# State-space steps: B row and decay factors in two bank pairs that change roles, every fourth product with the C row on GpSimd, D product two steps later

**Trace summary.** How to read it: one execution, slowest core, us unless ns; L and a number is a source line. 1 busy time by engine, 2 the same in 40 slices (tenths; PEclk the granted TensorE clock), 3 DMA queues, 4 the chain that set the end, 5 groups by cost and what they waited for, 6 DMA issues and landing times.

```text
span 4387.7 us, 62994 instructions
## 1 busy us (share of the span) xinstructions
PE 3848.2 (88%) x22576; PEld 1859.8 (42%) x22576; DVE 2977.0 (68%) x7850; ACT 2361.9 (54%) x4061; POOL 1222.8 (28%) x1835
## 2 busy tenths in 40 slices
PE   8899969999889989998886778998988999969999
PEld 5222335555422235555542234555554334433343
DVE  4899565777589967777437984666666873278732
ACT  3477743666457765665446543444453773327732
POOL 1100022433310013333023652111113333433334
PEclk8799978999879998999988998999997999979999
DMA  1100002222020012221000000000011100011000
GB/s 56 25 20 16 15 35 77 58 58 60 22 60 16 16 54 58 58 60 38 12 5 0 0 9 9 9 9 17 9 40 27 27 13 1 31 26 25 16 0 10
DMA packets 57936, 120.46 MB, mean 27 GB/s; under 512 B 17140, under 2 KB 17140, under 8 KB 56344
## 3 DMA queue, kind: packets, MB, share of 16 engines
q1 hardware_dynamic: 56472, 114.87, 9.8%
q10 hardware_dynamic: 1152, 1.57, 0.2%
HBM read 40.88 MB, written 1.05 MB: 10 GB/s over the span
## 4 chain that ended last, share of the span: by engine, by line
PE 54%; DVE 27%; ACT 7%; POOL 4%; issue 4%; SPq 2%; DMA 1%; ACTq 0%; POOLq 0%; DVEq 0%
PE PS L512 31%; DVE SM L1275 7%; PE PS L1185 7%; PE PS L1137 5%; DVE AR L2555 3%; PE PS L2751 3%; DVE AR L516 2%; PE PS L1167 2%; PE PS L539 1%; ACT PS L2499 1%; POOL SV L609 1%; DVE AR L597 1%; SPq L2090 1%; DVE AR L1986 1%; PE PS L1897 1%
## 5 line engine op out<-in xcount | busy, mean ns | idle before, releaser
L512 PE MATMUL PS<-AR,WS 128*128 128x512 f32 (+1 forms) x2112 | 1046.2, 634 | 76.9 <-DVE AR L516 30.6
L1237 ACT ACTIVATE AR<-PS 128x1024 f32<-128x1024 f32 (+3 forms) x896 | 788.9, 931 | 204.1 <-PE PS L1167 198.8
L1275 DVE TENSOR_REDUCE SM<-PS 128x1 f32<-128x512 f32 x1280 | 803.5, 683 | 72.2 <-PE PS L1137 70.8
L519 ACT ACTIVATE AR<-PS 128x512 f32<-128x512 f32 (+6 forms) x568 | 358.3, 635 | 517.1 <-PE PS L512 397.8
L512 PEld LDWEIGHTS PS<-AR,WS 128*128 128x128 f32 (+1 forms) x2112 | 398.2, 200 | 529.1 <-issue 399.9
L1137 PE MATMUL PS<-AR 51*128 51x512 bf16 (+3 forms) x1792 | 506.3, 381 | 64.9 <-DVE SM L1275 16.9
L1185 PE MATMUL PS<-AR 128*32 128x512 f32 (+3 forms) x3584 | 446.5, 571 | 2.5 <-POOL AR L1327 1.9
L1928 ACT ACTIVATE AR<-AR,SM 128x128 f32<-128x128 f32 x512 | 248.0, 486 | 269.5 <-DVE SM L516 266.9
L1137 PEld LDWEIGHTS PS<-AR 51*128 51x128 bf16 x1792 | 133.1, 94 | 599.0 <-DVE SM L1275 405.4
L512 PE MATMUL PS<-AR,H 115*115 115x128 bf16 (+3 forms) x912 | 210.8, 310 | 103.5 <-DVE TP L2558 37.5
L1167 PE MATMUL PS<-AR 51*128 51x512 bf16 (+3 forms) x1792 | 288.0, 365 | 8.3 <-ACT AR L1237 5.3
(11 more groups left out here) (319 smaller groups left out, 6844.3 us busy)
## 6 DMA issues: line engine op xcount, KB each, us to landing
TP<-RAW SPq DMA_DIRECT2D x512, 64.0 KB, 2.0
AR<-AR SPq DMA_DIRECT2D x720, 32.0 KB
VXT<-AR SPq DMA_DIRECT2D x120, 128.0 KB, 2.4
WS<-wall SPq DMA_DIRECT2D x4, 3654.5 KB, 11.1
WS<-wall SPq DMA_DIRECT2D x8, 902.5 KB, 4.5
WS<-wall SPq DMA_DIRECT2D x2, 3334.5 KB, 10.5
WS<-wall SPq DMA_DIRECT2D x1, 2384.0 KB, 8.8
WS<-wall SPq DMA_DIRECT2D x1, 1543.5 KB, 5.9
```

Of the source, the lines that this page charges most:

```text
L512: t = e.matmul(o, l, r, start=(n == 0), stop=(n == len(pairs) - 1))
L519: return e.activation(o, i, ACT.Copy, scale=1.0)
L1237: e.activation(pv[:, :, off:512], sv[:, :, off:512], ACT.Exp, scale=scale).then_inc(*F.at_exp.up((s, u, p2)))
L1275: e.tensor_reduce(top, bank(ring(n + g), m), AX.X, ALU.max).then_inc(*F.at_max.up((s, k, i, rr, k0, g)))
```

**Starting point.**

| what | before |
|---|---|
| time, median of 3 runs | 4389.55 us (4382.19 to 4393.57) |
| profiled execution: its time / its span | 4389.5 us / 4387.7 us |
| first scan starts / last scan starts | 2366.6 us / 2604.2 us |
| busy in the whole span: PE, DVE, ACT, POOL | 88%, 68%, 54%, 28% |
| busy in 2426 to 2486 us (60 us): PE, DVE, ACT, POOL | 44.95, 56.53, 32.93, 39.60 us |

**Computes.**

```python
u = silu(causal_dwconv(u, conv_w, conv_b))          # u: (2, 1024, 256)
dt, Bm, Cm = split(u @ x_proj_w, [8, 24])            # Bm, Cm: 16 states each
delta = softplus(dt @ dt_w + dt_b)
A = -exp(A_log)
dA  = exp(einsum('bld,dn->bldn', delta, A))
dBu = einsum('bld,bln,bld->bldn', delta, Bm, u)
# over the 1024 positions t:
hst = dA_t * hst + dBu_t
y   = einsum('bdn,bn->bd', hst, C_t)
y = y + u * D
y = y * silu(z)
return y @ out_proj_w
```

**Patch.**

`DA` gets two buffers, and the B row too, from the same four banks: `DA[0]` is the second B buffer and `DA[1]` the first. The B row of step k+3 goes into the banks whose decay factors scan k has read; ScalarE copies it out and then writes the factors of step k+2 there. In steps with k % 4 == 1 the scan writes to a buffer `MHP`, ScalarE copies the C row to `MCP`, and GpSimd does the product with the C row, after the `DU * B` product of step k+2. TensorE adds the product of step k-2 (before: k-1) in iteration k, and puts it ahead of the B row; VectorE reads `MY` after the second scan of the next group of 16.

```diff
-        DA = PS[:, 2048:3072]
+        DA = [PS[:, 2048:3072], PS[:, 0:1024]]
+        MHP, MCP = TP[:, 0:1024], TP[:, 1024:2048]
-        PB_, PC_ = PS[:, 0:1024], PS[:, 1024:2048]
+        PB_, PC_ = [DA[1], DA[0]], PS[:, 1024:2048]
+        def by_pool(k):
+            return k % 4 == 1
 # TensorE
-            for k in range(-2, len(STEPS) + 1):
+            for k in range(-3, len(STEPS) + 2):
                 if 0 <= k < len(STEPS):
...
                     t.then_inc(*F.ssm_c.up((s, k)))
-                    free[2] = free[3] = F.ssm_hc.on((s, k))
-                if k + 2 < len(STEPS):
...
-                if k >= 1:
-                    b, d, j = STEPS[k - 1]
-                    w.wait_ge(*F.ssm_hc.on((s, k - 1)))
+                    free[2] = free[3] = (F.ssm_c_copied if by_pool(k) else F.ssm_hc).on((s, k))
+                if k >= 2:
+                    b, d, j = STEPS[k - 2]
+                    w.wait_ge(*F.ssm_hc.on((s, k - 2)))
...
+                        t = e.matmul(MY[:, cs(o)], C("I"), DB[(k - 2) % 4][:, cs(o)], start=(j == 0), stop=(j == 15))
...
+                if k + 3 < len(STEPS):
+                    b, d, j = STEPS[k + 3]
+                    if k >= 0:
+                        w.wait_ge(*F.ssm_scan.on((s, k)))
...
+                    for o in range(2):
+                        t = mm(e, PB_[(k + 3) % 2][:, cs(o)], (H["J32"][:, j:j + 1].to_broadcast([96, 128]), BC[0:96, 1024 * b + 512 * o:1024 * b + 512 * o + 512]))
+                    t.then_inc(*F.ssm_b.up((s, k + 3)))
 # ScalarE
+                if k >= 0 and by_pool(k):
+                    w.wait_ge(*F.ssm_c.on((s, k)))
...
+                    copy(e, MCP, PC_).then_inc(*F.ssm_c_copied.up((s, k)))
+                if k + 3 < len(STEPS):
+                    if k >= -1:
+                        w.wait_ge(*F.ssm_bu.on((s, k + 1)))
+                    w.wait_ge(*F.ssm_b.on((s, k + 3)))
+                    copy(e, BS[(k + 3) % 2], PB_[(k + 3) % 2]).then_inc(*F.ssm_b_copied.up((s, k + 3)))
+                if -2 <= k < len(STEPS) - 2:
...
+                    w.wait_ge(*F.ssm_b_copied.on((s, min(k + 3, len(STEPS) - 1))))
+                    e.activation(DA[k % 2], MD[:, d, 1024 * b:1024 * b + 1024], ACT.Exp,
+                                 scale=MA[:, 16 * d + j:16 * d + j + 1]).then_inc(*F.ssm_da.up((s, k + 2)))
 # VectorE
+                db, hs = DB[k % 4], MHP if by_pool(k) else HS[k % 2]
...
+                e.tensor_tensor_scan(hs, DA[k % 2], db, 0.0, ALU.mult, ALU.add).then_inc(*F.ssm_scan.up((s, k)))
+                if j == 1 and k > 1:
+                    y_added(k - 2)
+                if not by_pool(k):
+                    w.wait_ge(*F.ssm_scan.on((s, k)))
+                    w.wait_ge(*F.ssm_c.on((s, k)))
+                    e.tensor_tensor(db, hs, PC_, ALU.mult).then_inc(*F.ssm_hc.up((s, k)))
+            y_added(len(STEPS) - 1)
 # GpSimd, after DB[k % 4] = DU * BS[k % 2]
+                if k >= 2 and by_pool(k - 2):
+                    w.wait_ge(*F.ssm_scan.on((s, k - 2)))
+                    w.wait_ge(*F.ssm_c_copied.on((s, k - 2)))
+                    e.tensor_tensor(DB[(k - 2) % 4], MHP, MCP, ALU.mult).then_inc(*F.ssm_hc.up((s, k - 2)))
```

More of the change, by code:

```diff
@@ L2428, in l2m_pe @@
                     for o in range(2):
-                        t = e.matmul(MY[:, cs(o)], C("I"), DB[(k - 1) % 4][:, cs(o)], start=(j == 0), stop=(j == 15))
-                    t.then_inc(*F.ssm_y.up((s, k - 1)))
+                        t = e.matmul(MY[:, cs(o)], C("I"), DB[(k - 2) % 4][:, cs(o)], start=(j == 0), stop=(j == 15))
+                    t.then_inc(*F.ssm_y.up((s, k - 2)))
                     if j == 15:
                         free[6] = free[7] = F.ssm_y_added.on((s, b, d))
+                if k + 3 < len(STEPS):
+                    b, d, j = STEPS[k + 3]
+                    if k >= 0:
+                        w.wait_ge(*F.ssm_scan.on((s, k)))
+                    elif k == -1:
+                        w.wait_ge(*F.ssm_b_copied.on((s, 0)))
+                    else:
+                        for p in ((0, 1), (4, 5))[k + 3]:
+                            w.wait_ge(*free[p])
+                    for o in range(2):
+                        t = mm(e, PB_[(k + 3) % 2][:, cs(o)], (H["J32"][:, j:j + 1].to_broadcast([96, 128]), BC[0:96, 1024 * b + 512 * o:1024 * b + 512 * o + 512]))
+                    t.then_inc(*F.ssm_b.up((s, k + 3)))
+            free[0] = free[1] = F.ssm_scan.on((s, len(STEPS) - 1))
             free[4] = free[5] = F.ssm_scan.on((s, len(STEPS) - 1))
@@ L2491, in l2m_act @@
             w.wait_ge(*F.ssm_a_negated.on(s))
-            for k in range(-2, len(STEPS)):
-                if k >= 0:
-                    b, d, j = STEPS[k]
+            for k in range(-3, len(STEPS)):
+                if k >= 0 and by_pool(k):
+                    w.wait_ge(*F.ssm_c.on((s, k)))
+                    if k >= 4:
+                        w.wait_ge(*F.ssm_hc.on((s, k - 4)))
+                    w.wait_ge(*F.ssm_softplus.on((s, 0, 1)))
+                    copy(e, MCP, PC_).then_inc(*F.ssm_c_copied.up((s, k)))
[5 more added lines that the diff above has]
+                if -2 <= k < len(STEPS) - 2:
+                    b, d, j = STEPS[k + 2]
                     if j == 0:
                         w.wait_ge(*F.ssm_softplus.on((s, b, d)))
[L2497 to L2501, removed]
                     if k >= 0:
-                        w.wait_ge(*F.ssm_bu.on((s, k)))
-                    w.wait_ge(*F.ssm_b.on((s, k + 2)))
-                    copy(e, BS[k % 2], PB_).then_inc(*F.ssm_b_copied.up((s, k + 2)))
+                        w.wait_ge(*F.ssm_scan.on((s, k)))
+                    w.wait_ge(*F.ssm_b_copied.on((s, min(k + 3, len(STEPS) - 1))))
+                    e.activation(DA[k % 2], MD[:, d, 1024 * b:1024 * b + 1024], ACT.Exp,
+                                 scale=MA[:, 16 * d + j:16 * d + j + 1]).then_inc(*F.ssm_da.up((s, k + 2)))
             for c in ALL:
@@ L2548, in l2m_dve, with y_added @@
                     e.tensor_tensor(m, m, soft_half(b, d), ALU.add).then_inc(*F.ssm_softplus.up((s, b, d)))
+            def y_added(k):
+                b, d, j = STEPS[k]
+                t_ = slice(1024 * b, 1024 * b + 1024)
+                w.wait_ge(*F.ssm_y.on((s, k)))
+                w.wait_ge(*F.ssm_du.on((s, b, d)))
+                stt(e, MU[:, d, t_], MU[:, d, t_], W("D")[:, d:d + 1], MY, ALU.mult, ALU.add).then_inc(*F.ssm_y_added.up((s, b, d)))
             for k, (b, d, j) in enumerate(STEPS):
-                t_, db, hs = slice(1024 * b, 1024 * b + 1024), DB[k % 4], HS[k % 2]
+                db, hs = DB[k % 4], MHP if by_pool(k) else HS[k % 2]
                 if k == 0:
@@ L2554, in l2m_dve @@
                 w.wait_ge(*F.ssm_bu.on((s, k)))
[L2555 to L2562, removed]
+                if by_pool(k) and k >= 4:
+                    w.wait_ge(*F.ssm_hc.on((s, k - 4)))
+                if not by_pool(k) and k >= 2 and not by_pool(k - 2):
+                    w.wait_ge(*F.ssm_hc.on((s, k - 2)))
+                e.tensor_tensor_scan(hs, DA[k % 2], db, 0.0, ALU.mult, ALU.add).then_inc(*F.ssm_scan.up((s, k)))
+                if j == 1 and k > 1:
+                    y_added(k - 2)
+                if not by_pool(k):
+                    w.wait_ge(*F.ssm_scan.on((s, k)))
+                    w.wait_ge(*F.ssm_c.on((s, k)))
+                    e.tensor_tensor(db, hs, PC_, ALU.mult).then_inc(*F.ssm_hc.up((s, k)))
+            y_added(len(STEPS) - 1)
             for c in ALL:
```

**Outcome.** The kernel needs nearly the same time, 0.24% less.

| what | before | after |
|---|---|---|
| time, median of 20 runs | 4389.66 us | 4380.49 us (4368.70 to 4390.68) |
| ratio after / before | | 0.9976, 95% interval 0.9968 to 0.9985 |
| profiled execution: span | 4387.7 us | 4379.8 us |
| stage: first scan to first gate product | 2366.57 to 2611.01: 244.4 us | 2364.88 to 2596.89: 232.0 us |
| last scan to first gate product | 6.8 us | 8.3 us |

A forecast was written before the change was run, and what follows sets the result against it. VectorE was taken to bound the 64 steps. Gains of 19.5 us (products) and some 11 us (waits), about 30 us, less 6 and 4 us given back, net 20 us: 4369 us, range 4357 to 4384.

The forecast's parts named there:

- What bounds the stage: In the 64 steps VectorE sets the pace: scan 2.29 us, product 1.22 us, 3.5 us a step; GpSimd needs 2.35 us.
- The wait at the end of sixteen states: At three inner ends, reading the sum later removes waits of about 2.8 us each and TensorE's slowness behind: some 11 us.
- The product on GpSimd in a quiet round: One product in four steps leaves VectorE, 19.5 us gained; GpSimd's buffer product costs back 0.4 us a round, 6 us.
- The step that failed: Between the steps, the three `DU` products on GpSimd push it about 1.5 us further each, costing 4 us.
- The strongest way to slower: TensorE, behind GpSimd's late product, repeatedly falls to low clock: 17.6 us a round against 14, near 4445 us; slower chance 0.05.

**Why the prediction was right in its direction and twice too large in its gain.**

The forecast was 4369 us, 20 us below the kernel before; the gain measured is 9.2 us (4380.5 against 4389.7 us). In what follows the stage runs from the start of the first scan to the start of the first gate product behind the 64 steps, and a round is four steps.

**What bounds the stage.** The prediction said that VectorE sets the pace of the 64 state-space steps, with a scan of 2.29 us and a product of 1.22 us. That held: a step took 3.48 us before, an undisturbed round of four 13.90 us.

**The wait at the end of sixteen states.** It said that adding each product two steps later frees VectorE of its wait for TensorE's sum and of the slow TensorE behind it, 11 us for three ends. This was right and slightly small. The wait fell from 2.85 to 0.22 us, and TensorE's granted clock, 0.50 behind that wait before, stays at 1.00. With every product back on VectorE, so that only the later D product and the two bank pairs were left of the change, the stage fell from 244.4 to 229.7 us and the program took 4378.3 us against 4392.3; 13.4 of these 14.7 us lie at the three ends, where 11 were forecast. **This is the main cause of the measured gain**: it alone brings more than the whole change, whose stage took 232.0 us. Whether the later product would do it without the bank pairs was not tested.

**The product on GpSimd in a quiet round.** The prediction took 1.22 us off each round and gave 0.4 us back, as GpSimd's two buffer products and the product with the C row follow one another behind TensorE's sum, just too slowly for the scan. Measured: a wait of 0.5 us in each round, and a round of 13.15 us instead of 13.82 with all products on VectorE. The step held, with 0.67 us a round where 0.8 were forecast.

**The step that failed** is the size of one term: "the three `DU` products on GpSimd push it about 1.5 us further each, 4 us" (`DU` is computed in quarters, three of them by GpSimd between the steps). They cost 4.4 us each. With the three `DU` products left out the stage fell from 232.0 to 218.8 us, 13.2 us in all. Two things were missed. First, where `DU` is computed GpSimd has four products in a row (buffer, product with the C row, `DU`, next buffer: one every 2.31 us from 2385.34 us, so to about 2394.6), and the next scan, due at 2391.9 us, waits 2.8 us for the last of them, 2.3 us more than in a quiet round. The prediction gave no working for its 1.5 us, and its own sum for a quiet round left no slack that could take up a part: there the buffer is ready at 9.55 us and the scan due at 9.2. So another product ahead of that buffer delays the scan by nearly all of its 2.36 us, which makes 7 us for three and not 4. Second, the delay does not end there. TensorE pauses 2.44 us meanwhile, its granted clock goes from 1.00 to 0.50 until about 2404 us, the next C row comes 1.8 us late, and the next round takes 15.28 instead of 13.15 us. With TensorE kept busy in the pause by matmuls that add zero, the clock stayed at 1.00 and that round took 13.16 us. So of 4.4 us, 2.3 are the delay and 2.1 the clock. The page "TensorE: Matmul & The Clock Gate" of the Trainium skill describes this under "HAM oscillation — how this bites in real kernels": a wait between groups of matmuls throttles the engine again and the next group starts slow. The traces agree, with 0.50 behind the pause and 1.00 with it filled; the pause here, 2.44 us, is shorter than the waits in that page's example.

**The strongest way to slower** was that TensorE, held behind GpSimd's late product, falls to its low clock in every round. It did not come: in quiet rounds in the middle of the stage TensorE pauses 0.95 us at most, its clock stays at 1.00, and no such round is long. The fall came three times, at the `DU` products.

**The sum.** Against the kernel with all products on VectorE, whose rounds take 13.82 us, the products on GpSimd gain 15 x 0.67 = 10.1 us and 1.4 us more in the three rounds with the read of the sum (14.07 against 15.20 us), and lose 13.2 us at the `DU` products and 0.5 us at the start. Behind the last scan they give back what the last three steps gain, as the sum waits for the last product on GpSimd (8.3 against 7.1 us up to the gate). Net a loss of 2.3 us, where the prediction had 19.5 - 6 - 4 = 9.5 us of gain: 9.2 us of the difference are the `DU` products, the rest the quiet rounds and the two ends of the stage. The rest of the change was forecast at 11 us and brought 14.7; this error of the other sign hides a part of the first. So some 20 us forecast became 14.7 - 2.3 = 12.4 us in the stage. Another 1.7 us go behind the stage, where the changed kernel's clock falls to 0.50 and the matmuls of `out_proj` take 12.26 us, against 10.57 with all products on VectorE. That leaves 10.7 us up to VectorE's first read of them. The program became 9.2 us shorter; its interval, 0.9968 to 0.9985, is 7 to 14 us and holds both. With only the three products of steps 5, 21 and 37 put back on VectorE, so that they no longer meet a `DU` product, the stage took 221.4 us and the program 4365.4 us, in the session in which the kernel before took 4392.3.

**What to carry to other kernels.**

When work moves to an engine that then has little slack (here 5 x 2.35 = 11.75 us of work in a round of 13.15), look for the steps in which that engine has something extra, and place the moved work elsewhere: three products of sixteen, put back, were worth 10.6 us. Price a late hand-over with what TensorE does while it waits: a scan that came 2.3 us later than in a quiet round cost 4.4 us here, since the clock fell. And before crediting a change of several parts to the part that moves the most work, take that part out: here the products on GpSimd had cost 2.3 us of the stage.

**What the runs showed of the hardware.**

Where the `DU` products meet the products with the C row, TensorE paused 0.20, 0.95 and 2.44 us, and then its granted clock fell from 1.00 to 0.50 for about 6 us. In quiet rounds it paused 0.65, 0.20 and 0.95 us and the clock stayed at 1.00. After such pauses it does not always stay there: behind the last scan, after the same work and pauses of 0.63 and 0.95 us, it fell to 0.50 in the kernel with the extra matmuls (2 to 3 us behind the start of that scan), while in the changed kernel it stayed at 1.00 until 10 us behind it; why the two differ is open.

VectorE and GpSimd hinder each other in some places and not in others. In the steps VectorE reads one operand from PSUM, and its product takes 1.22 us and GpSimd's about 2.35 us, overlapped or not. Ahead of the steps both add or multiply two tensors of SBUF, and both take longer, 3.36 and 3.2 us for 128x1024, where VectorE's same addition took 1.22 us with GpSimd idle (timeline of the kernel after; x2 stands for two instructions):

```profile
2355.91 2.36 DVE L2564 TENSOR_TENSOR AR<-AR,TP 128x1024 f32<-128x1024 f32 x2 [7.55 <-ACT TP L2499]
...
2357.29 3.19 POOL L2608 TENSOR_TENSOR AR<-AR 128x1024 f32<-128x1024 f32 x1 [65.16 <-DVE AR L2564]
2358.19 6.66 DVE L2564 TENSOR_TENSOR AR<-AR 128x1024 f32<-128x1024 f32 x2
...
2360.56 6.49 POOL L2616 TENSOR_TENSOR TP<-AR 128x1024 f32<-128x1024 f32 x2
```

The "GPSIMD Engine Reference" of the Trainium skill says the same under "Key points": the two share their SBUF interfaces, with contention where a VectorE instruction has two SBUF inputs. The trace agrees but for one case: the second of VectorE's two quick additions overlaps GpSimd's first product by 1.0 us and still took 1.22 us.
